# Recurrence of a graph network's dense layer: one group's sum as identity products, and an eviction placed ahead of the aggregates

## The edit

The sum h + tanh(h) of the two-tile group (`SUMMED = 3`) leaves GpSimd. TensorE forms it in the group's transpose bank as two accumulating products with the identity, 256 columns each, queued behind the transposes of the slot, and the silu of that group reads the bank and not `R[0]`. On VectorE the first tile of the next group's eviction moves up into the slot before, between the statistics and the aggregates, and the remaining one or two tiles stay at the start of the slot. The semaphore counts follow.

```diff
--- before.py
+++ after.py
@@ -22,6 +22,7 @@
 FG = [range(3 * g, min(3 * g + 3, NT)) for g in range(-(-NT // 3))]
 NF = len(FG)
 FCOLS = [slice(P * g[0], P * (g[-1] + 1)) for g in FG]
+SUMMED = 3
 EPS_LN = 1e-5
 ITERS = 30
 HID = 3 * P
@@ -38,6 +39,11 @@
     return buf[:, t * P:(t + 1) * P]
 
 
+def pool_sums(g, turn):
+
+    return turn * (NF - 1) + len([b for b in range(g + 1) if b != SUMMED])
+
+
 def recurrent_slots(eng, slot):
 
 
@@ -48,13 +54,13 @@
     end = ITERS * NF
 
     def fixed(n):
-        slot(lambda c: (n + c) % NF, lambda c: n + c + 1, lambda c: 0 <= n + c < end)
+        slot(lambda c: (n + c) % NF, lambda c: n + c + 1, lambda c: 0 <= n + c < end, lambda c: (n + c) // NF)
 
     for n in range(-NF, 0):
         fixed(n)
     with eng.Fori(0, ITERS - 1) as i:
         for k in range(NF):
-            slot(lambda c: (k + c) % NF, lambda c: i * NF + (k + c + 1), lambda c: True)
+            slot(lambda c: (k + c) % NF, lambda c: i * NF + (k + c + 1), lambda c: True, lambda c: i + (k + c) // NF)
     for n in range(end - NF, end):
         fixed(n)
 
@@ -232,6 +238,7 @@
         s_h = sem("h_ready")
         s_t = sem("tanh_ready")
         s_h1 = sem("h_plus_tanh")
+        s_sum = sem("h_plus_tanh_in_psum")
         s_h2 = sem("h_gated")
         s_st = sem("h_stats_ready")
         s_hv = sem("h_variance_ready")
@@ -539,7 +546,7 @@
 
             pe.wait_ge(s_f0_w, 1)
 
-            def slot(place, count, valid):
+            def slot(place, count, valid, turn):
                 if valid(1):
                     g = place(1)
                     pe.wait_ge(s_ht, count(1))
@@ -552,6 +559,12 @@
                     for n, t in enumerate(FG[g]):
                         last = nc.tensor.transpose(tile(PS[g], n), tile(R[0], t), ident[:])
                     last.then_inc(s_tr, 1)
+                if valid(4) and place(4) == SUMMED:
+                    g = place(4)
+                    out = PS[g][:, 0:P * len(FG[g])]
+                    pe.wait_ge(s_t, count(4))
+                    mm(out, ident[:], R[0][:, FCOLS[g]], start=True, stop=False)
+                    mm(out, ident[:], R[1][:, FCOLS[g]], start=False, stop=True).then_inc(s_sum, 1)
 
             recurrent_slots(pe, slot)
             aggregate(1, True)
@@ -853,16 +866,21 @@
             nc.scalar.activation(select_q, w2_both[:], ACT.Copy).then_inc(s_selected, 1)
             nc.scalar.preload_act_table(ACT.Silu)
 
-            def slot(place, count, valid):
+            def slot(place, count, valid, turn):
 
                 if valid(4):
                     c = FCOLS[place(4)]
                     act.wait_ge(s_h, count(4))
                     nc.scalar.activation(R[1][:, c], R[0][:, c], ACT.Tanh, scale=1 / GAIN).then_inc(s_t, 1)
                 if valid(3):
-                    c = FCOLS[place(3)]
-                    act.wait_ge(s_h1, count(3))
-                    nc.scalar.activation(R[0][:, c], R[0][:, c], ACT.Silu, scale=1 / GAIN).then_inc(s_h2, 1)
+                    g = place(3)
+                    c = FCOLS[g]
+                    if g == SUMMED:
+                        act.wait_ge(s_sum, turn(3) + 1)
+                        nc.scalar.activation(R[0][:, c], PS[g][:, 0:P * len(FG[g])], ACT.Silu, scale=1 / GAIN).then_inc(s_h2, 1)
+                    else:
+                        act.wait_ge(s_h1, pool_sums(g, turn(3)))
+                        nc.scalar.activation(R[0][:, c], R[0][:, c], ACT.Silu, scale=1 / GAIN).then_inc(s_h2, 1)
                 if valid(2):
                     g = place(2)
                     act.wait_ge(s_tr, count(2))
@@ -1104,9 +1122,9 @@
                 nc.gpsimd.tensor_tensor(rnorm[:, c], ssq[:, c], power[:, c], ALU.pow).then_inc(s_rnorm, 1)
             rstd(1, GAIN)
 
-            def slot(place, count, valid):
-
-                if valid(4):
+            def slot(place, count, valid, turn):
+
+                if valid(4) and place(4) != SUMMED:
                     c = FCOLS[place(4)]
                     pool.wait_ge(s_t, count(4))
                     nc.gpsimd.tensor_tensor(R[0][:, c], R[0][:, c], R[1][:, c], ALU.add).then_inc(s_h1, 1)
@@ -1530,14 +1548,16 @@
             norm_stats(x, add_first)
             normalise(R[0], 1, s_h, FG)
 
-            def slot(place, count, valid):
+            def slot(place, count, valid, turn):
+                def evict(g, m):
+                    t = FG[g][m]
+                    return nc.vector.scalar_tensor_tensor(tile(R[0], t), tile(PS[NF + g], m), rss[:, t:t + 1], f0_b[:], ALU.mult, ALU.add)
+
                 if valid(0):
 
                     g = place(0)
-                    dve.wait_ge(s_hr, count(0))
-                    dve.wait_ge(s_p, count(0))
-                    for m, t in enumerate(FG[g]):
-                        ins = nc.vector.scalar_tensor_tensor(tile(R[0], t), tile(PS[NF + g], m), rss[:, t:t + 1], f0_b[:], ALU.mult, ALU.add)
+                    for m in range(1, len(FG[g])):
+                        ins = evict(g, m)
                     ins.then_inc(s_h, 1)
                 if valid(2):
 
@@ -1546,6 +1566,12 @@
                     for t in FG[g]:
                         ins = nc.vector.bn_stats(stats[:, t, 0:6], tile(R[0], t))
                     ins.then_inc(s_st, 1)
+                if valid(1):
+                    dve.wait_ge(s_hr, count(1))
+                    dve.wait_ge(s_p, count(1))
+                    evict(place(1), 0)
+                if valid(2):
+                    g = place(2)
                     dve.wait_ge(s_x, 16)
                     dve.wait_ge(s_st, count(2))
                     for t in FG[g]:
```

## What the kernel has to compute

```python
def _L0_ffn_ref(x, ln_w, ln_b, W, b):
    N_ITERS = 30
    def _layernorm(x, w, bias):
        mu = jnp.mean(x, axis=-1, keepdims=True)
        var = jnp.mean(jnp.square(x - mu), axis=-1, keepdims=True)
        return (x - mu) * jax.lax.rsqrt(var + EPS) * w + bias
    def step(h, _):
        h = h + 0.01 * jnp.tanh(h)
        h = h * jax.nn.sigmoid(h)
        h = _layernorm(h, ln_w, ln_b)
        h = jnp.einsum('bsc,dc->bsd', h, W) + b
        return (h, None)
    x, _ = jax.lax.scan(step, x, None, length=N_ITERS)
    return x
...
x = x + _L0_gnn_ref(_layernorm(x, axis=-1), adj, L0_gnn_W)
x = x + _L0_ffn_ref(_layernorm(x, axis=-1)[None], L0_ffn_ln_w, L0_ffn_ln_b, L0_ffn_W, L0_ffn_b)[0]
...
```

## Baseline

| | before |
|---|---|
| median of three runs | 887.96 us |
| the profiled execution, its time | 887.13 us |
| its span | 885.3 us |
| TensorE clock granted, mean | 0.915 of full |
| recurrence, first to last eviction | 88.8 to 294.5 us |
| busy in 180 to 200 us: PE | 14.26 of 20 us |
| VectorE (DVE) | 18.24 of 20 us |
| ScalarE (ACT) | 14.66 of 20 us |
| GpSimd (POOL) | 19.54 of 20 us |
| TensorE clock in that stretch | 1.00 |
| one turn of four groups | 6.93 us (199.75 to 206.68) |

### Profiler output for the unedited kernel

The page is one execution under the profiler, slowest core; times in us unless marked ns, Lnnn a source line. Parts: engine busy times, 40 slices in busy tenths (PEclk is TensorE's granted clock), DMA queues, the critical chain, the costliest instruction groups (busy, mean ns, idle before and its releaser), DMA issues.

```text
span 885.3 us, 12884 instructions
## 1 busy us (share of the span) xinstructions
PE 706.0 (80%) x3855; PEld 551.7 (62%) x3855; DVE 525.0 (59%) x1962; ACT 400.2 (45%) x846; POOL 261.5 (30%) x312
## 2 busy tenths in 40 slices
PE   4594777777777594788899599999996799796997
PEld 3483555555555483565444488888885677585775
DVE  5516999999999717755741454545455254615454
ACT  4404677776777213345567433233231046401564
POOL 2115999999999306200000100000001000101000
PEclk9987999999999696589999699999998979986999
DMA  7505500000000000100000001122320000000011
GB/s 285 172 0 229 200 0 0 0 0 0 0 0 0 1 0 1 36 1 1 0 1 19 18 1 60 61 88 73 136 88 15 1 7 27 21 1 4 13 36 38
DMA packets 17105, 36.13 MB, mean 41 GB/s; under 512 B 3546, under 2 KB 14252, under 8 KB 16812
## 3 DMA queue, kind: packets, MB, share of 16 engines
q1 hardware_dynamic: 17068, 35.66, 11.4%
HBM read 27.03 MB, written 8.62 MB: 40 GB/s over the span
## 4 chain that ended last, share of the span: by engine, by line
PE 55%; POOL 15%; DVE 12%; issue 10%; ACT 5%; DMA 2%; SPq 0%; POOLq 0%; DVEq 0%; ACTq 0%
POOL rss L1117 11%; PE bank L723 6%; PE bank L570 6%; PE bank L571 5%; PE bank L572 5%; PE bank L778 4%; PE bank L518 4%; PE bank L784 4%; POOL work L1112 4%; PE bank L519 4%; PE bank L522 3%; PE bank L629 3%; PE bank L676 2%; DMA work<-in_adj_t 2%; PE bank L646 2%
## 5 line engine op out<-in xcount | busy, mean ns | idle before, releaser
L553 PE MATMUL bank<-ident,work 128*128 128x128 f32 x330 | 63.3, 297 | 68.0 <-ACT work L865 65.4
L1112 POOL TENSOR_TENSOR work<-work 128x384 f32<-128x384 f32 x120 | 112.1, 935 | 6.2 <-ACT work L861 5.9
L1261 DVE SCALAR_TENSOR_TENSOR x<-bank,wcol,x 128x128 f32<-128x128 f32 x242 | 68.4, 344 | 63.3 <-PE bank L784 33.8
L547 PE MATMUL bank<-f_m,work 128*128 128x128 f32 x660 | 102.8, 290 | 0.0
L1117 POOL TENSOR_TENSOR rss<-mv,power 128x3 f32<-128x3 f32 x120 | 99.1, 826 | 1.4 <-DVE mv L1552 1.4
L1540 DVE SCALAR_TENSOR_TENSOR work<-bank,rss,f_b 128x128 f32<-128x128 f32 x330 | 94.5, 339 | 6.0 <-POOL rss L1117 5.0
L1078 POOL TENSOR_TENSOR rss<-mv,power 128x4 f32<-128x4 f32 (+1 forms) x15 | 15.4, 1038 | 270.2 <-DVE mv L1175 270.2
L994 ACT ACTIVATE work<-bank 128x512 f32<-128x512 f32 (+1 forms) x72 | 40.5, 562 | 114.5 <-PE bank L572 114.4
L547 PEld LDWEIGHTS bank<-f_m,work 128*128 128x128 f32 x660 | 83.8, 193 | 11.9 <-ACT work L869 9.8
L553 PEld LDWEIGHTS bank<-ident,work 128*128 128x128 f32 x330 | 34.6, 142 | 90.7 <-ACT work L865 78.3
L861 ACT ACTIVATE work<-work 128x384 f32<-128x384 f32 x120 | 59.6, 497 | 64.5 <-DVE work L1540 58.7
(11 more groups left out here) (243 smaller groups left out, 1351.2 us busy)
## 6 DMA issues: line engine op xcount, KB each, us to landing
work<-in_adj_t SPq DMA_DIRECT2D x11, 704.0 KB, 6.1
adj_lo_store<-adj_lo SPq DMA_DIRECT2D x1, 7744.0 KB, 21.4
adj_lo<-adj_lo_store SPq DMA_DIRECT2D x6, 704.0 KB, 4.0
adj_lo<-adj_lo_store SPq DMA_DIRECT2D x1, 3520.0 KB, 13.0
work<-in_moe_w SPq DMA_DIRECT2D x16, 192.0 KB, 2.4
w_both<-in_l_w SPq DMA_DIRECT2D x14, 128.0 KB, 2.1
w_both<-in_moe_w SPq DMA_DIRECT2D x8, 192.0 KB, 2.4
w_both<-in_l_w SPq DMA_DIRECT2D x14, 64.0 KB, 1.9
```

The lines of the kernel that those rows point to most:

```text
L547: last = mm(tile(PS[NF + g], n), tile(R[2], t), f0_m[:], start=True, stop=True)
L553: last = nc.tensor.transpose(tile(PS[g], n), tile(R[0], t), ident[:])
L1112: nc.gpsimd.tensor_tensor(R[0][:, c], R[0][:, c], R[1][:, c], ALU.add).then_inc(s_h1, 1)
L1261: ins = nc.vector.scalar_tensor_tensor(tile(x, t), tile(dst_bank, t % 4), wcol[s][:, t:t + 1], tile(x, t), ALU.mult, ALU.add)
```

## Timing with the edit

The edit cost 1.7% of the run time.

The changed kernel took 901.92 us (median of four runs, 900.02 to 902.46) against 887.09 us before (median of four runs, 881.46 to 890.31): 1.0169 times the time before, 95% interval 1.0119 to 1.0219, 14.8 us more. The profiled execution took 902.14 us, its span is 900.4 us, and the granted TensorE clock in the recurrence is 1.00 (0.97 in its first 30 us).

A forecast was written before the change was run, and what follows sets the result against it. The prediction took a loop through several engines to bound the recurrence's 30 turns of 6.93 us; turns of 7.25 to 7.3 us add 0.34 us x 30 = 10 us, so 898 us, range 884 to 910.

The forecast's parts named there:

- The add taken off GpSimd shortens nothing: GpSimd, two-tile group's add: its 0.73 us runs inside a 1.67 us wait for eviction and tanh, so removal leaves idle time.
- The rival that GpSimd's 98% busy share was the limit: GpSimd in the recurrence: its throughput limits, a turn falls 0.73 us, 22 us in all; faster by over 1%: 0.15.
- the loop named in the prediction: Group 0 in the recurrence: GpSimd's add and powers, VectorE's eviction, ScalarE's tanh, next add; 6.93 us a turn.
- What closes the turn before is the loop through GpSimd's power; VectorE has 0.2 us of idle: Recurrence before the change: group 0's power releases its eviction, closing 6.93 us; VectorE idles about 0.2 us a turn.
- The new order costs 0.25 us on the loop, 0.45 us on the loop of groups 0 and 2: VectorE's split evictions: aggregates delay each tanh about 0.25 us; GpSimd loop 7.18 us, loop of groups 0 and 2 7.25.
- The products take 0.9 to 1.1 us and a loop through group 1's projection comes to about 7.3 us: TensorE between transposes and next projection: two 256-column products delay group 1's projection; its loop estimated at about 7.3 us.
- 0.34 us times 30, 10 us: Recurrence total: a turn rises to 7.25 to 7.3 us, 0.34 us more over 30 turns, giving 898 us.

## Afterwards

### Why the prediction was right on the time, and which of its steps were off

The measured outcome is a slower kernel: 901.92 us after 887.09, 14.8 us more, where 898 us was forecast with a range of 884 to 910. The main cause is a loop through TensorE. The two identity products stand in its queue ahead of group 1's projection, and the rearranged VectorE queue lengthens the same loop at two other places. A turn of the recurrence takes 7.33 us along it, 6.93 before. Apart, the two parts cost little: the products alone gave a turn of 6.98 us (887.57 us), the new order alone 7.08 us (890.41 us). Together they gave 7.33 and not 7.13, because they lengthen one loop. Against that of 6.98 us it has:

- 0.20 us between the start of group 1's eviction and its add (1.71 us after, 1.51 with the products alone): three aggregates stand between the first tile and the rest, and the tanh wants all tiles.
- 0.15 us between the add of group 2 and its silu (1.24 us after, 1.09 with the products alone): group 3's eviction is split as well, with three aggregates between its two tiles, so its tanh starts at 207.33, 0.88 us after the end of its power (0.73 with the products alone). The silu of group 2 is queued behind that tanh on ScalarE and starts at 207.65, 0.24 us after its own add had ended.

The Trainium skill, "ScalarE: Activation LUTs", section "What ACT_TABLE_LOAD costs", says that one ACTIVATE after another overlaps it by about 93 ns; the trace agrees, as the silu starts 0.10 us before the tanh ends at 207.75. So it was the tanh that held it. Taking the two products out of the full change brought 7.33 down to 7.09, where the loop through the evictions of groups 0 and 2 and GpSimd's powers takes over. A third product brought it up to 7.76, by 0.43 us, which is one product's whole place on the queue.

Point by point:

- "The add taken off GpSimd shortens nothing": right. With the two-tile group's add left out altogether and the old order kept, a turn stayed at 6.93 us (885.86 us, 0.9972 of before, 0.9931 to 1.0013), and GpSimd's wait for the next tanh grew from 0.15 to 0.75 us. The rival that GpSimd's 98% busy share was the limit, with 866 us, fell with that run. But the loop named in the prediction is not what kept the turn at 6.93 us: VectorE's queue did (next point), and its 0.17 us before group 0's eviction are in that run too.
- "What closes the turn before is the loop through GpSimd's power; VectorE has 0.2 us of idle": wrong in part. The trace puts the idle time before group 0's eviction down to the power, but the aggregates had ended at the same time (206.51), and the eviction began 0.17 us later. With one tile's statistics left out, the aggregates ended 0.2 us ahead of the power, the eviction followed the power by 0.03 us, and the turn fell to 6.78 us (881.94 us), with GpSimd busy 19.95 of 20 us. VectorE's queue and GpSimd's loop lay within 0.15 us of each other, and VectorE's was the longer. Nor was 0.2 us its idle time: at 18.24 of 20 us busy it is idle 0.61 us a turn.
- "The new order costs 0.25 us on the loop, 0.45 us on the loop of groups 0 and 2": the mechanism was right, the size too large. The delay of the tanh is there (1.14 us after the eviction's start, 0.90 before), but the turn with the new order alone was 7.08 us and not 7.18 to 7.25. On the first of the two loops the missing 0.1 us is that same 0.17 us: with VectorE waiting already, the eviction follows the power by 0.03 us. That wait had been counted into the loop of 6.93 us and stayed in the sum. On the loop of groups 0 and 2 the second delay was 0.14 us, with two aggregates there and not three: the 7.08 us are 6.70 and the delays of 0.24 and 0.14, where the prediction added 0.45 to 6.8.
- "The products take 0.9 to 1.1 us and a loop through group 1's projection comes to about 7.3 us": right in the mechanism and the size of the loop, but in part by luck. The two take 0.87 us of TensorE's queue (208.60 to 209.47), just under the range given; at the pace it starts from, six pieces in 0.93 us, eight would be 1.24. The loop measured 7.33, but no sum stood behind "about 7.3", and nothing said that this loop needs both parts of the change: with the products alone it came to 6.98. By the Trainium skill, "FP8 and Floating Point Precision", section "TensorE Precision Notes", a true FP32 product makes four passes; four times 256 columns at 2.4 GHz would be 0.43 us by estimate, and the trace agrees with 0.43 us from one product to the next.
- "0.34 us times 30, 10 us": a turn grew by 0.40 us, so 12 us, and the recurrence by 12.5 us in the trace. The loop through TensorE, put at "about 7.3", was the one that counted, and the sum went between it and the 7.25 of the evictions' loop, which measured 7.08: a turn takes the longest of its loops, not their mean. The rest of the 14.8 us lies outside the recurrence and within the scatter of runs of the kernel before (881.46 to 890.31 us).

### What to carry to other kernels

In a software pipeline whose turn repeats over several in-order queues, an engine's busy share does not price a removal. Follow each closed loop once around, from an instruction to its own next occurrence, and compare the loops: work removed from an engine that is not on the longest one turns into waiting (a 0.73 us add out, 0.6 us more of waiting for one tanh, the turn unchanged), and two additions that are each almost free (0.05 and 0.15 us a turn) can add to one loop and cost 0.40. When an operation moves to another engine, look at what stands behind it in that queue; and when a split operation is interleaved with others, its consumer waits for the last piece.

### What the runs showed of the hardware

An idle time that the profile puts down to a releaser can hold the engine's own delay. The 0.17 us before group 0's eviction, put down to GpSimd's power, were there in the kernel before and in the runs that kept its order and all its statistics; in the runs where VectorE had been waiting for 0.22 us or more, the eviction followed the power by 0.03 to 0.04 us. What the 0.17 us is made of is open. VectorE steps back to the start of its loop there, but that alone does not explain it: in the new order the step back lies between the aggregates and the second tile, and from the start of the one to the start of the other it is 0.24 us there (221.27 to 221.51 with the new order alone) as at the next group (222.87 to 223.11).

TensorE's granted clock fell within the recurrence in the run with three products and nowhere between 120 and 270 us of the others. One of those places, us by us (busy PE, PEld, DVE, ACT, POOL; clock):

```profile
252.00:253.00 1.00, 0.50 (x5) 0.31 (x3) 0.74 (x7) 0.99 (x3) 1.00 (x2) 1.00 0.00 0
253.00:254.00 1.00, 1.00 (x7) 0.96 (x6) 0.89 (x6) 0.67 (x2) 1.00 (x2) 0.60 0.00 0
254.00:255.00 1.00, 1.00 (x7) 1.00 (x6) 0.33 (x2) 0.54 (x2) 0.23 (x1) 0.50 0.00 0
255.00:256.00 1.00, 1.00 (x4) 0.82 (x4) 1.00 (x8) 0.16 (x1) 0.66 (x1) 0.50 0.00 0
256.00:257.00 1.00, 1.00 (x5) 0.83 (x4) 0.40 (x3) 0.36 (x1) 0.75 (x2) 0.69 0.00 0
257.00:258.00 1.00, 1.00 (x10) 0.91 (x8) 0.00 (x0) 0.70 (x2) 0.44 (x1) 1.00 0.00 0
```

It is at its lower level, 1.2 GHz, for some 3 us, with TensorE busy about half the time in the microsecond before it fell and all the time through it. That turn took 8.97 us (group 1's eviction at 249.07 and 258.04) and not 7.76, 1.2 us more. There are four such turns, every sixth one: from one power of group 3 to the next it is 8.97 us from 156.13, 203.94, 251.74 and 299.54, and 7.75 to 7.78 us in the turns between. The clock is 0.83 over the 10 us around each and 1.00 in between, as for the first two:

```profile
155.00:165.00 10.00, 7.84 (x43) 6.82 (x44) 7.17 (x39) 5.80 (x15) 7.01 (x9) 0.83 0.00 0
165.00:203.00 38.00, 29.25 (x193) 24.38 (x192) 29.96 (x162) 24.50 (x59) 30.01 (x36) 1.00 0.00 0
203.00:213.00 10.00, 8.04 (x45) 7.03 (x46) 7.21 (x40) 5.75 (x15) 7.19 (x9) 0.83 0.00 0
```

Four times 1.2 us is 4.8 of the 5 us by which that run's recurrence grew beyond its third product. Why the clock fell there and not in the other runs is open.
